# Prologue work brought forward, softmax taken apart, maxima split before their turn, loops written out

### What does this kernel compute?

```
# layer 0 attention: batch 0 only gives xg and alpha (8 heads of 64, 32 landmarks)
attn1 = softmax(q k_l^T); attn2 = softmax(q_l k_l^T); attn3 = softmax(q_l k^T)
z = attn2^T / (max of row sums * max of column sums)       # both over all 32 batches
for _ in range(6):
    xz = attn2 @ z
    z = 0.25 * z @ (13 I - xz @ (15 I - xz @ (7 I - xz)))
out = attn1 @ (z @ (attn3 @ v)) + conv33(v); xg = (out @ out_w + out_b)[0]
enc = xg + dense
A_raw = segment_sum(adj_vals * ((enc wq)(enc wk)^T)[0][adj_rows, adj_cols], adj_rows)
alpha = softmax(A_raw)                                      # 256 rows
xl = alpha * (dense @ wv_w + wv_b); sw = sigmoid(-xl) ** 2
x  = xl * 2 * sw + 2 * enc * (1 - sw)
# layer 0 ffn: rows and weights rounded to int8, product, scaled back
# layer 1 attention: 16 heads of 8, q = k = v = x wq^T + bq, softmax(q q^T / sqrt(128)) q, then wu, bu
# layer 1 ffn: top-2 routing over 8 experts, hidden 688
```

### What does the change do?

1. In phase A, groups 1 to 5, the first group's rows are turned and the first batch's queries, keys and values and the first group's value rows are made (`early_pe`, `early_act`, `early_pool`). Phase B no longer makes them, and the first round no longer norms and turns the first group. VectorE adds `xg` to that group's rows at the end of phase B.
2. In phase B the landmark softmax is done after each pair of heads instead of after all four, with its column sums by quarter, and the small products of `attn1` and `attn3` are put between the steps of the pseudo-inverse.
3. In the layer-1 attention the maxima are split into parts before they are turned: VectorE works on 128 x 16 instead of 16 x 128, TensorE turns 128 x 128 in bfloat16 instead of 128 x 16 in float32, and ScalarE copies the result.
4. Loops over groups and rounds are written out. GpSimd calls its reduction once on idle data.

```diff
-MROWS = 96
+MROWS = 3 * 2 * PB
...
+        def turned_maxima(c):
+
+            return side_bank(c).bitcast(BF16)[:, 0:P]
...
-            def parts(c):
-
-                dve.wait_ge(S["a_mxT"], NPC * n + c + 1)
+            def split(c):
+
+                dve.wait_ge(S["a_mx"], PB * (NPC * n + c + 1))
                 if c >= 2:
-                    dve.wait_ge(S["a_slot"], PB * (NPC * n + c - 1))
-                mt, hi = side_bank(c)[0:R, :], MP[c % 2][0:R, :]
-                ch.link(dve.tensor_scalar(hi, mt, -1.0, None, ALU.mult))
-                ch.link(dve.scalar_tensor_tensor(mrest[0:R, :], mt, -1.0, hi, ALU.mult, ALU.subtract))
-                ch.step(dve.tensor_copy(MP[c % 2][32:32 + R, :], mrest[0:R, :]))
-                ch.link(dve.tensor_copy(mmid[0:R, :], mrest[0:R, :]))
-                dve.tensor_tensor(MP[c % 2][64:64 + R, :], mrest[0:R, :], mmid[0:R, :],
-                                  ALU.subtract).then_inc(S["a_mp"], 1)
+                    dve.wait_ge(S["a_mxT"], NPC * n + c - 1)
+                m, parts = mx[c % 2].rearrange("p a b -> p (a b)"), MS[c % 2]
+                ch.link(dve.tensor_scalar(parts[:, 0, :], m, -1.0, None, ALU.mult))
+                ch.link(dve.scalar_tensor_tensor(mrest, m, -1.0, parts[:, 0, :], ALU.mult, ALU.subtract))
+                ch.link(dve.tensor_copy(parts[:, 1, :], mrest))
+                dve.tensor_tensor(parts[:, 2, :], mrest, parts[:, 1, :], ALU.subtract).then_inc(S["a_ms"], 1)
...
+                    if li == 3:
+                        split(c + 1)
...
+            def turned(c):
+                act.wait_ge(S["a_mxT"], NPC * n + c + 1)
+                act.copy(MP[c % 2], turned_maxima(c)).then_inc(S["a_mp"], 1)
...
+                if li == 5 and c + 1 < NPC:
+                    turned(c + 1)
...
-                pe.wait_ge(S["a_mx"], PB * (NPC * n + c + 1))
+                pe.wait_ge(S["a_ms"], NPC * n + c + 1)
                 if c >= 1:
                     pe.wait_ge(S["a_va"], NPC * n + c + 1)
-                pe.transpose(side_bank(c)[0:2 * PB, :], mx[c % 2].rearrange("p a b -> p (a b)"),
-                             ident[:, :]).then_inc(S["a_mxT"], 1)
+                pe.transpose(turned_maxima(c), MS[c % 2].rearrange("p a b -> p (a b)"),
+                             identb[:, :]).then_inc(S["a_mxT"], 1)
...
-                                   pick[0:MROWS, q * PB + b:q * PB + b + 1].broadcast_to([MROWS, P]),
-                                   MP[c % 2][0:MROWS, :].rearrange("p (o t) -> p o t", o=1).broadcast_to([MROWS, 2, P]),
+                                   pick[:, q * PB + b:q * PB + b + 1].broadcast_to([P, P]),
+                                   MP[c % 2].rearrange("p (o t) -> p o t", o=1).broadcast_to([P, 2, P]),
...
+        EARLY = {1: "turn", 2: "query", 3: "key", 4: "value", 5: "gate"}
+        H23 = H[:, 2:4, :].rearrange("p a b -> p (a b)")
+
+        def early_pe(pe, g):
+
+            step = EARLY.get(g)
+            if step is None:
+                return
+            if step != "turn":
+                pe.wait_ge(S["z0_cp"], g - 1)
+            if step == "turn":
+                for t in range(TG):
+                    mm = pe.transpose(H23[:, t * P:(t + 1) * P], xn[:, t, :], ident[:, :])
+            elif step in ("query", "key"):
+                lo = 0 if step == "query" else 512
+                for c in range(4):
+                    mm = pe.matmul(H23[:, c * SEQ:(c + 1) * SEQ], wqkv[:, lo + c * P:lo + (c + 1) * P], dT0,
+                                   start=True, stop=True)
+            elif step == "value":
+                for u in range(2):
+                    mm = pe.matmul(H[:, 2 + u, :], dT0[:, u * P:(u + 1) * P], wqkv[:, 1024:1536],
+                                   start=True, stop=True)
+            else:
+                for t in range(TG):
+                    mm = pe.matmul(H23[:, t * P:(t + 1) * P], turned0[:, t * P:(t + 1) * P], wv[:, :],
+                                   start=True, stop=True)
+            mm.then_inc(S["z0_mm"], 1)
+
+        def early_act(act, g):
+
+            step = EARLY.get(g)
+            if step is None:
+                return
+            hold(act, S["z0_mm"], g)
+            if step == "query":
+                i = act.mul(qT0.rearrange("p a b -> p (a b)"), H23, DH ** -0.5)
+            else:
+                i = act.copy({"turn": turned0, "key": kT0.rearrange("p a b -> p (a b)"),
+                              "value": v0.rearrange("p a b -> p (a b)"), "gate": turned0}[step], H23)
+            i.then_inc(S["z0_cp"], 1)
+
+        def early_pool(pool, g):
+
+            if g == 0:
+                hold(pool, S["ln_xn"], TG * (ln2(0) + 1))
+                pool.tensor_copy(rows00, xn[:, :, :]).then_inc(S["z0_keep"], 1)
+            elif EARLY.get(g) == "gate":
+                hold(pool, S["z0_cp"], g)
+                pool.tensor_tensor(sg0, sg0, wvb[:, :].rearrange("p (o d) -> p o d", o=1).broadcast_to([P, TG, D]),
+                                   ALU.add).then_inc(S["z0_sg"], 1)
...
         def b_pe(pe):
-            pe.wait_ge(S["ln_xn"], TG * (L_B + 1))
-            for u in range(2):
-                mm = pe.transpose(PS[:, 0, u * P:(u + 1) * P], xn[:, u, :], ident[:, :])
-            mm.then_inc(B("t1")[0], 1)
-            pe.wait_ge(*B("dT", 1))
-            pe.wait_ge(S["ed_cp"], 1)
-            for c in range(4):
-                o = (c // 2, slice((c % 2) * SEQ, (c % 2 + 1) * SEQ))
-                pe.matmul(H[:, o[0], o[1]], wqkv[:, c * P:(c + 1) * P], dT0, start=True, stop=True)
-                mm = pe.matmul(H[:, 2 + o[0], o[1]], wqkv[:, 512 + c * P:512 + (c + 1) * P], dT0,
-                               start=True, stop=True)
-            mm.then_inc(B("qk")[0], 1)
-            for u in range(2):
-                mm = pe.matmul(Y[:, u, :], dT0[:, u * P:(u + 1) * P], wqkv[:, 1024:1536], start=True, stop=True)
-            mm.then_inc(B("v")[0], 1)
-
-            pe.wait_ge(*B("qT", 1))
-            pe.wait_ge(*B("kT", 1))
+            pe.wait_ge(S["lm_cp"], LEAD + NG)
...
+            def column(a):
+                pe.wait_ge(S["b_sm"], a + 1)
+                pe.matmul(H[:, a, :], blk, seg(a).rearrange("p a b -> p (a b)"), start=True,
+                          stop=True).then_inc(S["b_cs"], 1)
+
+            for a in range(3):
+                column(a)
             pe.wait_ge(S["b_s2a"], 16)
             for c in range(4):
                 for j in range(2):
                     mm = pe.matmul(Y[32 * c:32 * c + 32, j, 0:SEQ], ql0[64 * j:64 * j + 64, c, :],
                                    kT0[64 * j:64 * j + 64, c, :], start=True, stop=True, skip_group_check=True)
             mm.then_inc(B("a3")[0], 1)
-
-            pe.wait_ge(*B("sm", 1))
-            s2f = S2.rearrange("p a b c -> p (a b c)")
-            for a in range(4):
-                mm = pe.matmul(H[:, a, :], blk, s2f[:, a * 512:(a + 1) * 512], start=True, stop=True)
-            mm.then_inc(B("cs")[0], 1)
+            pe.wait_ge(S["b_s2d"], 16)
+            for u in range(2):
+                for c in range(4):
+                    for j in range(2):
+                        o = u * P + c * 32
+                        mm = pe.matmul(HALVES[:, j, o:o + 32], qT0[64 * j:64 * j + 64, c, u * P:(u + 1) * P],
+                                       kl0[64 * j:64 * j + 64, c, :], start=True, stop=True)
+            mm.then_inc(B("a1")[0], 1)
+            column(3)
...
+            beside = {(1, 1): turned3, (2, 0): lambda: values3(0), (2, 1): lambda: values3(1), (3, 0): turned1,
+                      (4, 0): lambda: bands(0), (4, 1): lambda: bands(2), (5, 0): lambda: bands(4),
+                      (5, 1): lambda: bands(6)}
...
             pool.memset(XB, 0.0).then_inc(S["xb0"], 1)
+            pool.partition_all_reduce(idle[:, 2:4], idle[:, 0:2], P, RMAX)
...
+            def shift(c):
+                dve.wait_ge(S["b_s2a"], 4 * (c + 1))
+                dve.wait_ge(S["b_s2d"], 4 * (c + 1))
+                ch.link(dve.tensor_reduce(of(mx2, c), seg(c), AX.X, ALU.max))
+                dve.tensor_tensor(seg(c), seg(c), bc(of(mx2, c), 16, LM), ALU.subtract).then_inc(S["b_sh"], 1)
+
+            def normal(c):
+                dve.wait_ge(S["b_ex"], c + 1)
+                ch.link(dve.tensor_reduce(of(sm2, c), seg(c), AX.X, ALU.add))
+                ch.link(dve.reciprocal(of(sm2, c), of(sm2, c)))
+                dve.tensor_tensor(seg(c), seg(c), bc(of(sm2, c), 16, LM), ALU.mult).then_inc(S["b_sm"], 1)
+
+            def total(c):
+                dve.wait_ge(S["b_sm"], c + 1)
+                ch.step(dve.tensor_reduce(of(mx2, c), seg(c), AX.X, ALU.add))
+
+            def column(a):
+                dve.wait_ge(S["b_cs"], a + 1)
+                ch.step(dve.tensor_reduce(cmx[:, a:a + 1], H[:, a, :], AX.X, ALU.max))
+
             for c in range(4):
-                dve.wait_ge(S["b_l"], c + 1)
+                dve.wait_ge(S["b_l"], 2 * c + 1)
                 if c >= 1:
```

(137 more changed lines are left out.)

282 lines of the change are left out of this document (126 added, 156 removed), and 7 rows, old and new, of the table B_STEPS.

### What does the profiler show before the change?

The page is one execution under the profiler, slowest core; times in us unless marked ns, Lnnn a source line. Parts: engine busy times, 40 slices in busy tenths (PEclk is TensorE's granted clock), DMA queues, the critical chain, the costliest instruction groups (busy, mean ns, idle before and its releaser), DMA issues.

```text
span 2611.5 us, 42692 instructions
## 1 busy us (share of the span) xinstructions
PE 2059.9 (79%) x13612; PEld 1590.8 (61%) x13612; DVE 1475.1 (56%) x4206; ACT 1231.8 (47%) x2621; POOL 646.5 (25%) x659
## 2 busy tenths in 40 slices
PE   2667764278787878998899889887998999878884
PEld 1455443166655655785677568756875786665674
DVE  5786442654375585557556755665566457257422
ACT  4765312344355455545554555455554445434421
POOL 2111003223022033124312331232233224113042
PEclk9777885589998998999999999989999999988997
DMA  7100000001211211222231223121322222211221
GB/s 240 29 0 0 1 1 0 13 29 54 63 48 51 67 52 52 71 61 57 59 82 51 51 57 83 49 54 53 87 59 65 57 70 71 64 53 51 52 60 47
DMA packets 228961, 141.40 MB, mean 54 GB/s; under 512 B 116490, under 2 KB 206733, under 8 KB 228755
## 3 DMA queue, kind: packets, MB, share of 16 engines
q1 hardware_dynamic: 174320, 85.60, 13.1%
q0 software_dynamic: 16960, 34.74, 4.6%
q10 hardware_dynamic: 37474, 18.46, 2.4%
HBM read 82.48 MB, written 57.16 MB: 53 GB/s over the span
## 4 chain that ended last, share of the span: by engine, by line
PE 50%; DVE 21%; ACT 10%; issue 9%; DMA 4%; POOL 3%; SPq 2%; DVEq 1%; ACTq 0%; POOLq 0%
PE PS L899 14%; PE PS L867 8%; PE PS L1192 4%; PE PS L1155 3%; PE PS L1173 3%; PE PS L1178 3%; DVE small L327 2%; PE PS L1367 2%; DVE AR L1077 2%; ACT AR L357 2%; DVE xnT L1254 2%; ACT AR L1128 2%; ACT AR L828 1%; PE PS L902 1%; DVE AR L786 1%
## 5 line engine op out<-in xcount | busy, mean ns | idle before, releaser
L899 PE MATMUL PS<-AR,W 128*128 128x256 f32 x2560 | 635.9, 395 | 22.3 <-DVE AR L786 17.5
L786 DVE TENSOR_TENSOR AR<-AR,PS 128x512 f32<-128x512 f32 (+1 forms) x384 | 228.4, 596 | 611.8 <-ACT AR L828 485.1
L899 PEld LDWEIGHTS PS<-AR,W 128*128 128x128 f32 x2560 | 485.3, 199 | 91.4 <-DVE AR L786 15.6
L828 ACT ACTIVATE AR<-PS 128x512 f32<-128x512 f32 (+1 forms) x384 | 200.8, 524 | 540.9 <-PE PS L899 422.7
L1128 ACT ACTIVATE AR<-PS 128x512 f32<-128x512 f32 x512 | 304.6, 599 | 307.2 <-PE PS L1178 302.2
L1077 DVE TENSOR_REDUCE AR<-PS 128x2 f32<-128x512 f32 x512 | 339.3, 688 | 172.1 <-PE PS L1155 164.4
L867 PE MATMUL PS<-AR,WO 128*128 128x256 f32 (+1 forms) x1536 | 355.9, 382 | 0.0
L867 PEld LDWEIGHTS PS<-AR,WO 128*128 128x128 f32 (+1 forms) x1536 | 294.3, 192 | 41.9
L1155 PE MATMUL PS<-AR 128*128 128x256 bf16 x1024 | 210.3, 294 | 55.7 <-DVE AR L1077 32.5
L1178 PE MATMUL PS<-AR,pick 96*128 96x256 bf16 x1024 | 207.9, 286 | 31.4 <-DVE AR L1090 31.3
L734 POOL DMA_INDIRECT AR<-YE,gidx1c x128 | 128.9, 1007 | 378.0 <-issue 274.5
(11 more groups left out here) (356 smaller groups left out, 2820.5 us busy)
## 6 DMA issues: line engine op xcount, KB each, us to landing
AR<-XE SPq DMA_DIRECT2D x128, 128.0 KB, 2.2
YE<-AR ACTq DMA_DIRECT2D x128, 128.0 KB
AR<-QD SPq DMA_DIRECT2D x384, 32.0 KB
QD<-AR SPq DMA_DIRECT2D x8, 768.0 KB, 5.5
AR<-KD SPq DMA_DIRECT2D x64, 96.0 KB
W<-in_L_ffn_w_kernel_dram SPq DMA_DIRECT2D x2, 2560.0 KB, 13.8
OD<-AR SPq DMA_DIRECT2D x128, 36.0 KB
X<-in_L_attn_dense_dram SPq DMA_DIRECT2D x8, 512.0 KB, 4.8
```

The lines of the kernel that those rows point to most:

```text
L786: ins = dve.tensor_tensor(hf[:, cols], gl[i % 2][:, cols], H[:, 2 * (i % 2) + 1, cols], ALU.mult)
L899: mm = pe.matmul(H[:, b0, b * CAP:(b + 1) * CAP], w0[:, e, hb * P:(hb + 1) * P], xeT[e % 2], start=True, stop=True)
```

### How long did it take before?

| what | value |
|---|---|
| median of 3 runs | 2622.32 us (2620.93 to 2624.93) |
| the profiled execution | 2613.32 us, span 2611.5 us |
| PE busy (TensorE products) | 2059.9 us, 79% |
| DVE busy (VectorE) | 1475.1 us, 56% |
| ACT busy (ScalarE) | 1231.8 us, 47% |
| POOL busy (GpSimd) | 646.5 us, 25% |
| chain that ended last, by engine | PE 50%, DVE 21%, ACT 10%, issue 9%, DMA 4%, POOL 3% |
| stage 100 to 420 us (phase A, then B from about 282) | PE busy 217.14 us of 320, granted clock 0.77 |
| stage 420 to 560 us (end of B, first rounds) | PE busy 51.65 us of 140, granted clock 0.57 |
| stage 1000 to 2000 us (rounds) | PE busy 882.10 us of 1000, granted clock 0.96 |

### Did it help?

The kernel now needs 4.3% less time.

| what | before | after |
|---|---|---|
| median | 2621.05 us (2613.16 to 2625.50, 8 runs) | 2507.78 us (2498.20 to 2514.34, 8 runs) |
| ratio | 1 | 0.9565, 95% interval 0.9543 to 0.9587 |
| span of the profiled execution | 2611.5 us | 2508.9 us |
| PE busy | 2059.9 us | 2034.1 us |
| DVE busy | 1475.1 us | 1425.6 us |

The medians lie 113 us apart, the two traces 102.6 us (the traced execution of before is one of its fastest). The prediction was 2537 us, range 2495 to 2580: the time fell inside the range, and the gain was a third larger than the sum of 85 us.

The account below looks back on a forecast made before the run. Phase B was taken as bound by a chain of small dependent steps, the rounds by TensorE. Terms -15 - 16 + 6 - 22 + 5 - 25 - 13 - 5 = -85 us gave 2537 us, range 2495 to 2580.

Parts of the forecast that it names:

- Phase B starts at once: Start of phase B: with the first batch's operands already made, the landmark products start at once, about 15 us less.
- Softmax by pair of heads: Phase B softmax, 34 us before: an estimated 14 us stay behind the last pair, four pairs some 4 us longer; 16 us less.
- Products between the steps of the pseudo-inverse: Phase B: the products put between the pseudo-inverse's steps cost about 6 us there.
- First round: First gated step: with the xg sum on VectorE and value rows ready, it follows phase B directly, about 22 us less.
- Phase A: Phase A gets some forty TensorE instructions and five large copies: 5 us more on the path.
- 5 us less for all loops: Loops written out, over groups and rounds: 5 us less.
- Attention: Maxima in the rounds: 25 us of TensorE's 31.3 us wait saved, and 13 us for VectorE's relief and the shorter turn.
- The rival: Attention: ScalarE's copy among the exponentials holds TensorE 2 us each of 64 times, 128 us, about 2665 us; chance slower 0.04.

### Why was the prediction right, and where its terms were off?

**Main cause of the measured outcome.** Two things carry most of it. First, the chain that leads from phase A to the first gated step of the rounds is 56.3 us shorter (452.3 to 396.0 us in the traces). Second, the eight attentions are 41 us shorter (690 to 649 us). TensorE waited 31.4 us for the split maxima in front of the shifted products before and not at all after, while a wait of 22.4 us now stands in front of the turn; its idle time in the attentions fell by 20.1 us, and its busy time by 20.9 us at a higher granted clock.

The runs bear out the second by itself: with the old handling of the maxima back, the kernel took 2548.8 us instead of 2507.8, and with the new handling alone on the kernel before, 2583.2 us instead of 2623.1. Of the first they bear out the end: with the sum of `xg` put back on GpSimd behind its fills, the kernel took 2529.1 us. The operands made early (16.1 us) and the softmax by pair (23.1 us) stand on the two traces; no run took either out. Writing out the loops is the third part: alone it took the kernel from 2623.1 to 2595.7 us (25 us by ratio, 18 to 32). In the traces it shows as 9.2 us of phase A and some 6 us in each of two gaps between attentions.

**Phase B starts at once: predicted 15 us, measured 16.1.** The operands were ready, and the first landmark products of phase B followed the last ones of phase A after 2.1 us instead of 18.2, both counted from start to start.

**Softmax by pair of heads: predicted 16 us net, measured 23.1.** From the first landmark products to the pseudo-inverse it took 39.9 us instead of 63.0. The mechanism was right, the sizes were not. The prediction counted 34 us behind the last pair of heads, up to 362.86 us; the first product of the pseudo-inverse started at 361.12, so it was 32.3 us. After, 8.9 us are left there (318.95 to 327.89), not 14, and the stretch of the four pairs in front of it took 31.0 us instead of 30.8, not 4 us more. The 14 us would have been right without GpSimd's reduction on idle data: with that call left out, the first reduction over partitions starts 5.9 us after its operand is ready, and the same piece takes 14.6 us. The diff showed the call, and I costed it at nothing. Before, the reduction also started 5.95 us late (350.25 to 356.20), but products of TensorE beside it ended only at 358.9, so it held up nothing. The Trainium skill (GPSIMD Engine Reference, section 2.1 Instruction dispatch) puts the first call of a freshly loaded GpSimd kernel at about 6 us that no instruction of the profile shows; the 5.59 us in front of the idle call and the 5.9 us agree. That such a load is what happens here no row shows.

**Products between the steps of the pseudo-inverse: predicted 6 us more, measured 6.3, but not for the stated reason.** The stretch took 47.2 us instead of 40.9. The granted clock explains it (1.00 is 2.4 GHz, 0.50 is 1.2 GHz). Stretches of it, of the kernel before and then of the kernel after (the columns are the stretch and its length, busy us and count of PE, PEld, DVE, ACT and POOL, then the granted clock, the share of the DMA engines and GB/s):

```profile
361.00:390.00 29.00, 23.08 (x144) 17.65 (x144) 7.59 (x18) 3.39 (x9) 0.00 (x0) 1.00 0.01 1
390.00:402.00 12.00, 8.76 (x34) 7.16 (x33) 2.53 (x6) 1.14 (x3) 0.00 (x0) 0.53 0.00 0
```

```profile
328.00:353.00 25.00, 20.45 (x71) 16.11 (x72) 6.93 (x18) 3.83 (x11) 0.00 (x0) 0.50 0.00 0
353.00:375.00 22.00, 17.47 (x123) 13.12 (x122) 6.48 (x15) 4.06 (x9) 0.00 (x0) 1.00 0.00 1
```

At the lower level each of the first two iterations took 8.8 and 8.7 us (327.89, 336.69, 345.42), and at the higher one 6.35 us before, though nothing stands between the steps of the first and only 0.9 us of products between those of the second. The last three iterations after, at the higher level and with products between their steps, took 5.9, 6.4 and 6.4 us: there the products cost next to nothing. With the loops alone written out, the old code took 37.2 us for the whole stretch at a clock of 1.00. Three other kernels with the new code in this stretch took 43.6 to 43.9 us at 0.80 to 0.82, and a fourth took 47.3 us at 0.73 like the kernel after. In the three the third iteration, at the higher level, took 7.75 us, 1.4 us more than before. So the products cost 1 or 2 us rather than 6 (an estimate from these iterations), and the rest goes with the clock. The agreement to 0.3 us is luck.

**First round: predicted 22 us, measured 29.4.** From the products behind the pseudo-inverse to the first gated step it took 20.9 us instead of 50.3. GpSimd's 16 fills stood in front of its sum of `xg`, as foreseen: from VectorE's last step of phase B (426.45) to the gated step it was 25.9 us, and 0.1 us after. With the sum put back behind the fills VectorE waited 26.05 us again. The other 3.6 us came in the last products of phase B, at a higher granted clock (0.79 against 0.64), and are hardly the change's: with the loops alone written out, the same products took 19.8 us instead of 24.4, at 0.85. The prediction's two marks, 426.68 and 452.32 us, lie 25.6 us apart, and it took 22 of them without a reason. In them stand 7.15 us between GpSimd's last fill and its first sum, a start-up like the one above in the other direction; it was 6.84 us in the kernel with the loops alone written out. The value rows had to be ready too: before, VectorE added their bias at 440.2 us, after 9.1 us of waiting for TensorE, and only then waited 11.5 us for the sum, so moving the sum alone could have gained some 11 us (an estimate from these rows).

**Phase A: predicted 5 us more, and 5 us less for all loops.** Both sizes were wrong, by errors that nearly cancel. With the loops alone written out, the last landmark products of phase A began at 270.7 us instead of 279.9 (280.5 in the kernel with the new maxima alone, which keeps the loops), so the loop over groups cost 9.2 us. In the kernel after they began at 285.9: the early products, copies and waits cost 15.2 us there, not 5. The groups with an early step took 31.2 to 31.8 us instead of 28.2 to 29.4, and the last group, which has none, 33.5 us in both. TensorE's busy time shows it too: 131.2 us from 100 us to 288, the end of phase A, against 117.2 us from 100 to 273 us in the kernel with only the loops changed, 14.0 us more. The prediction went by the number of instructions and left out that phase A runs at a granted clock of 0.75. The last of these products began between 283.4 and 289.1 us in five kernels with the same phase A, so the 15 us are known to within that. The loop over rounds gave 6 to 8 us at each of two gaps between attentions, which the term of 5 us for all loops had not priced; this is the step of the sum that was most undersized, 25 us against 5.

**Attention: predicted 38 us, measured 41.** The step took 25 of the 31.3 us that TensorE waited, and 13 us for VectorE's relief and the shorter turn. (The five operations of VectorE took 234 to 285 ns, not 285 each.) What happened is a little different. The wait went only in part, and the rest moved: TensorE now waits 22.4 us for the split in front of the turn, while the wait in front of the scores fell from 32.5 to 24.8 us. Idle time fell by 20.1 us (95.7 to 75.6). The other 20.9 us are busy time: the turn is 3.2 us cheaper (17.8 to 14.6), and the rest goes with the granted clock, 0.93 before, 0.97 after, 0.94 with the old handling back and 0.97 with the new handling alone. That the clock rises because the waits are fewer is what these four say together, but no run changed the clock by itself, so it is not shown. The Trainium skill (TensorE: Matmul & The Clock Gate, Part 1) says that the throttled state is the default and that activity releases it, and the four traces agree with it. VectorE's lower load was tested by itself: with 39 us of other work put back on it behind the split, the attentions took 654 us and the kernel 2517.4 us. So some 5 us of the gain by the attentions, or 13 us by the ratio, are due to it. In that kernel TensorE's idle time rose by 5.5 us and neither its busy time nor the clock changed, so idle time and clock do not always move together.

**The rival did not come.** ScalarE's copy among the exponentials was to hold TensorE by 2 us each, 128 us in all. TensorE waited 1.1 us in all for it. The copy waits 26.0 us for the turn, but ScalarE was idle 302 us for the shifted products before and 229 us after, so it had room.

**What was given back.** From the first gated step to the first attention it took 273 us instead of 267. Some 3 us of it are VectorE's: eight quantizing operations took 3.95 us instead of 1.67 and the one behind them 1.40 instead of 0.69, now that GpSimd's fills run beside them. With the sum put back behind the fills, these operations come after the fills and took 1.66 and 0.69 us again. The other 3 us need no cause in the change: with only the loops written out the same stretch took 271 us with VectorE's operations as before.

### What carries over to other kernels?

Where a stage is a chain of small dependent steps, look at what the first wait of the next stage really stands behind: here it was an engine's unrelated fills, and moving one sum of 2.5 us to another engine was worth 21 to 27 us, with the other operand of the step ready in time. In a stage that TensorE bounds, a wait taken away can be worth more than its length (idle time less by 20 us came with busy time less by 21 us here, at a higher granted clock), but not each time: 5.5 us of idle time put back cost no more than themselves. Work brought forward is not free where it lands: price it at the clock and the dependencies of that stage (15 us here, not 5). And where a short stage runs partly at the lower clock, its length tells little of a change: here the same code took 37.2 us in one kernel and 40.9 in another.

### What did the runs show of the hardware that was not expected?

- GpSimd's first reduction over partitions after plain operations started 5 to 6 us late: 5.59 us in front of the idle call, 5.9 us after its operand in the kernel without the call and 5.95 us in the kernel before. Its first two-operand sum after reductions came 7 to 8 us late (7.15, 6.84, 7.69 and 7.73 us in four traces). Fills (memsets) between them did not pay: they started within 0.1 us of the end of VectorE's step that they wait for. The late start hides completely behind another wait that is long enough (10.34 us here).
- With a loop over six groups written out, phase A was 9.2 us shorter; with a loop over three rounds written out, each of two gaps between attentions was 6 us shorter.
- Beside GpSimd's fills, VectorE's quantizing operations (128x128 each, times a scalar) took up to 2.4 times as long (3.95 against 1.67 us for the same eight, and 1.66 us again where the fills had ended). A maximum over 128x1024 just before them took 1.22 us, as without fills, and the fills beside the slow ones up to 1.38 us instead of 0.94.
- The stretch of the pseudo-inverse ran at both levels of TensorE's clock within 50 us, in another order from kernel to kernel: high, then low before; low until 353 us, then high after; high throughout with the loops alone written out. An iteration took 6.35 us at the one level and 8.8 us at the other.
